# Graph-network kernel: lower exponentials in PSUM by head, a ring of six upper blocks, score rows from TensorE, third layer finished tile by tile

## What was changed

The third layer adds bias, PReLU and residual to each tile as its sum arrives, takes mean and variance with bn_stats and bn_aggr, and ScalarE writes the normalised tiles in four parts. The combined attention weights are computed during the GCN stage. Score rows, before transposed and broadcast through DRAM, come from a matmul whose stationary operand is the source score vector repeated in 128 columns; it runs before the products, and the products alternate with the first penalties. In the loop the lower exponentials go to three PSUM banks by head, the upper ones to a ring of six blocks instead of three, VectorE's min/max runs once per head, and the two sets of sum banks become one.

```diff
+PARTS2 = ((0, 8), (8, 16), (16, 22), (22, NT))
+ROOTS2 = 3
...
-            root_of_variance(nc, act, M["var_ready"], M["std_ready"], M["stats"], 4)
+            for n, (lo, hi) in enumerate(PARTS2):
+                act.wait_ge(M["var_ready"], ROOTS2 + n + 1)
+                nc.scalar.activation(scale[:, 0, lo:hi], scale[:, 0, lo:hi], ACT.Sqrt).then_inc(M["std_ready"], 1)
+                act.wait_ge(scaled, n + 1)
+                for t in range(lo, hi):
+                    ins = nc.scalar.activation(M["h"][:, t, :], M["x"][:, t, :], ACT.Relu, bias=scale[:, 1, t:t + 1],
+                                               scale=scale[:, 0, t:t + 1])
+                ins.then_inc(normed, 1)
...
-            with v.Fori(0, NT // 2) as i:
-                for b in range(2):
-                    v.wait_ge(summed, i * 2 + (b + 1))
-                    nc.vector.tensor_copy(agg[:, bass.ds(i * 2 + b, 1), :], aps[b][:, :].unsqueeze(1)).then_inc(taken, 1)
-            v.wait_ge(summed, NT)
-            link(nc.vector.tensor_copy(agg[:, NT - 1, :], aps[0][:, :]))
-            v.wait_ge(taken, NT - 1)
-            full = [P, NT, F]
-            x, h = M["x"][:, :, :], M["h"][:, :, :]
-            link(nc.vector.tensor_tensor(agg[:, :, :], agg[:, :, :], bcast(M["vec"][:, B2, :].unsqueeze(1), full), ALU.add))
-            link(nc.vector.tensor_scalar(xc[:, :, :], agg[:, :, :], 0.0, M["prelu"][:, 0:1], ALU.min, ALU.mult))
-            link(nc.vector.scalar_tensor_tensor(xc[:, :, :], agg[:, :, :], 0.0, xc[:, :, :], ALU.max, ALU.add))
-            link(nc.vector.tensor_tensor(x, x, xc[:, :, :], ALU.add))
-            layer_norm(nc, v, link, M["var_ready"], M["std_ready"], h, x, xc[:, :, :], sq[:, :, :], M["stats"], nth=4)
+
+            def finish(n, lo, hi):
+
+                nc.vector.tensor_scalar(scale[:, 0, lo:hi], mv[:, lo:hi, 1], EPS, None, ALU.add).then_inc(M["var_ready"], 1)
+                v.wait_ge(M["std_ready"], ROOTS2 + n + 1)
+                link(nc.vector.reciprocal(scale[:, 0, lo:hi], scale[:, 0, lo:hi]))
+                nc.vector.scalar_tensor_tensor(scale[:, 1, lo:hi], mv[:, lo:hi, 0], -1.0, scale[:, 0, lo:hi], ALU.mult,
+                                               ALU.mult).then_inc(scaled, 1)
+
+            for t in range(NT):
+                x, y, p = M["x"][:, t, :], agg[:, t, :], xc[:, t, :]
+                v.wait_ge(summed, t + 1)
+                nc.vector.tensor_tensor(y, aps[t % 2][:, :], M["vec"][:, B2, :], ALU.add).then_inc(taken, 1)
+                v.wait_ge(taken, t + 1)
+                link(nc.vector.tensor_scalar(p, y, 0.0, M["prelu"][:, 0:1], ALU.min, ALU.mult))
+                link(nc.vector.scalar_tensor_tensor(p, y, 0.0, p, ALU.max, ALU.add))
+                link(nc.vector.tensor_tensor(x, x, p, ALU.add))
+                link(nc.vector.bn_stats(bn[:, t, :], x))
+                link(nc.vector.bn_aggr(mv[:, t, :], bn[:, t, :]))
+                for n, (lo, hi) in enumerate(PARTS2):
+                    if t == hi - 1:
+                        finish(n, lo, hi)
...
+            sp.dma_start(w4[:, 0:2 * F], A["L3_gnn_gat_w"][:, :]).then_inc(w4_in, 16)
+            for n, name in enumerate(("L3_gnn_att_src", "L3_gnn_att_dst")):
+                sp.dma_start(att[:, 2 * n:2 * n + 2, :].rearrange("p h f -> p (h f)"),
+                             A[name].rearrange("h f -> (h f)").partition_broadcast(P)).then_inc(w4_in, 16)
...
+            v.wait_ge(w4_in, 48)
+            for n in range(4):
+                link(nc.vector.tensor_tensor(scratch[:, :], w4[:, n % 2 * F:n % 2 * F + F], att[:, n, :], ALU.mult))
+                link(nc.vector.tensor_reduce(w4[:, 2 * F + n:2 * F + n + 1], scratch[:, :], AX.X, ALU.add))
+            link(nc.vector.tensor_copy(M["score"][:, :, :], bcast(w4[:, 2 * F:2 * F + 2].unsqueeze(2), [P, 2, P])))
...
+        RING = 6
...
-        low = M["h"][:, :, :].rearrange("p t f -> p (t f)")[:, 0:2 * H * 512].rearrange("p (r a c) -> p r a c", r=2, a=H)
-        scratch = part[:, 0, :]
+        halves = [M[n][:, :, :].rearrange("p t f -> p (t f)")[:, 0:RING // 2 * H * 512].rearrange("p (r a c) -> p r a c", r=RING // 2, a=H)
+                  for n in ("hT", "h")]
+        up = lambda n: halves[n % RING // (RING // 2)][:, n % (RING // 2), :, :]
...
-        aps = [[ps(f"aps{n}{k}", [P, 512], F32) for k in range(3)] for n in range(2)]
+        aps = [ps(f"aps{k}", [P, 512], F32) for k in range(3)]
+        low = [ps(f"low{k}", [P, 512], F32) for k in range(3)]
...
-            sp.wait_ge(at_copied, 1)
-            sp.dma_start(D["rows"][0:H * NT, :], arow_s[:, :]).then_inc(row_out, 16)
-            sp.wait_ge(row_out, 16)
-            sp.dma_start(arow[:, :, :].rearrange("p h n -> p (h n)"),
-                         D["rows"][0:H * NT, :].rearrange("a n -> (a n)").partition_broadcast(P)).then_inc(row_in, 16)
...
-                nc.scalar.activation(haug[:, t, :, 0:F], aps[0][t % 2][:, 0:H * F].rearrange("p (h f) -> p h f", h=H), ACT.Copy)
-                nc.scalar.activation(acol[:, :, t], aps[0][t % 2][:, H * F:AW], ACT.Copy).then_inc(pr_taken, 1)
-            act.wait_ge(at_done, 1)
-            nc.scalar.activation(arow_s[:, :], aps[0][2][0:H * NT, 0:P], ACT.Copy).then_inc(at_copied, 1)
+                nc.scalar.activation(haug[:, t, :, 0:F], aps[t % 3][:, 0:H * F].rearrange("p (h f) -> p h f", h=H), ACT.Copy)
+                nc.scalar.activation(acol[:, :, t], aps[t % 3][:, H * F:AW], ACT.Copy).then_inc(pr_taken, 1)
...
-                if n >= 2:
-                    act.wait_ge(z_done, n - 1)
+                if n >= RING:
+                    act.wait_ge(mm_done, n - RING + 1)
                 for a in range(H):
-                    nc.scalar.activation(low[:, n % 2, a, 0:c], row[:, 1, a, :], ACT.Exp, bias=acol5[:, t, a:a + 1])
-                if n >= RINGS:
-                    act.wait_ge(mm_done, n - RINGS + 1)
-                for a in range(H):
-                    ins = nc.scalar.activation(up[:, n % RINGS, a, 0:c], row[:, 0, a, :], ACT.Exp, bias=acol[:, a, t:t + 1])
-                ins.then_inc(ex_done, 1)
-            root_of_variance(nc, act, M["var_ready"], M["std_ready"], M["stats"], 6)
+                    if H * n + a >= 3:
+                        act.wait_ge(z_done, H * n + a - 2)
+                    nc.scalar.activation(low[(H * n + a) % 3][:, 0:c], row[:, 1, a, :], ACT.Exp, bias=acol5[:, t, a:a + 1])
+                    nc.scalar.activation(up(n)[:, a, 0:c], row[:, 0, a, :], ACT.Exp, bias=acol[:, a, t:t + 1]).then_inc(ex_done, 1)
...
-            v.wait_ge(pr_taken, NT)
-            nc.vector.tensor_scalar(acol5[:, :, :], acol[:, 0:H, :].rearrange("p h t -> p t h"), 0.2, None, ALU.mult).then_inc(wv, 1)
-            v.wait_ge(row_in, 16)
+            for i in range(H * NTB):
+                a, k = divmod(i, NTB)
+                end = min(512 * k + 512, NT * P)
+                v.wait_ge(at_done, i + 1)
+                nc.vector.tensor_copy(arow[:, a, 512 * k:end], low[i % 3][:, 0:end - 512 * k]).then_inc(at_copied, 1)
+            v.wait_ge(at_copied, H * NTB)
...
+                if g == 0:
+                    v.wait_ge(pr_taken, NT)
+                    v.wait_ge(wv, 1)
+                    nc.vector.tensor_scalar(acol5[:, :, :], acol[:, 0:H, :].rearrange("p h t -> p t h"), 0.2, None,
+                                            ALU.mult).then_inc(wv, 1)
...
-                sums = lambda j, a: aps[g % 2][(j * H + a) // 3][:, (j * H + a) % 3 * (F + 1):(j * H + a) % 3 * (F + 1) + F + 1]
+                sums = lambda j, a: aps[(j * H + a) // 3][:, (j * H + a) % 3 * (F + 1):(j * H + a) % 3 * (F + 1) + F + 1]
...
-                v.wait_ge(ex_done, n + 1)
-                nc.vector.scalar_tensor_tensor(up[:, n % RINGS, :, 0:c], up[:, n % RINGS, :, 0:c], 1e38, low[:, n % 2, :, 0:c],
-                                               ALU.min, ALU.max).then_inc(z_done, 1)
-                if g and t == 4:
+                for a in range(H):
+                    v.wait_ge(ex_done, H * n + a + 1)
+                    nc.vector.scalar_tensor_tensor(up(n)[:, a, 0:c], up(n)[:, a, 0:c], 1e38, low[(H * n + a) % 3][:, 0:c],
+                                                   ALU.min, ALU.max).then_inc(z_done, 1)
+                if g and t == 3:
                     divide(g - 1)
...
-            pe.wait_ge(wv, 1)
-            for t in range(NT):
-                if t >= 2:
-                    pe.wait_ge(pr_taken, t - 1)
-                nc.tensor.matmul(aps[0][t % 2][:, 0:AW], M["hT"][:, t, :], w[:, :], start=True, stop=True).then_inc(pr_done, 1)
-            pe.wait_ge(pr_taken, NT)
-            nc.tensor.transpose(aps[0][2][0:H * NT, 0:P], acol[:, 0:H, :].rearrange("p h t -> p (h t)"), M["ident"][:, :]).then_inc(at_done, 1)
-            pe.wait_ge(at_copied, 1)
+            for i in range(H * NTB):
+                a, k = divmod(i, NTB)
+                end = min(512 * k + 512, NT * P)
+                if i >= 3:
```

(87 more changed lines are left out.)

## The computation

```python
h = jnp.maximum(_layernorm(x, axis=-1), 0.0)
x = x + _L2_gnn_ref(h, W, bias, prelu_a, edge_weight, src, dst)   # third layer
h = jnp.maximum(_layernorm(x, axis=-1), 0.0)
x = x + _L3_gnn_ref(h, ...)                                       # fourth layer

# third layer
h = jnp.einsum('ni,oi->no', x, W)
out = segment_sum(edge_val[:, None] * h[edge_dst], edge_src) + bias
out = jnp.where(out >= 0, out, prelu_a[0] * out)

# fourth layer: GCN, layer norm, SiLU, then attention of two heads (GAT), layer norm, SiLU
h = (x @ W).reshape(num_nodes, heads, C)
a_src = jnp.sum(h * att_src, axis=-1)
a_dst = jnp.sum(h * att_dst, axis=-1)
e = a_src[src] + a_dst[dst]
e = jnp.where(e > 0, e, 0.2 * e)
m = segment_max(e, dst)
ex = jnp.exp(e - m[dst])
alpha = ex / segment_sum(ex, dst)[dst]
out = jnp.mean(segment_sum(h[src] * alpha[:, :, None], dst), axis=1) + b
```

## Baseline

| what | before |
|---|---|
| time, median of 3 runs | 4653.65 us (4649.42 to 4658.85) |
| profiled execution, its own time | 4649.46 us |
| its span in the trace | 4647.7 us |
| granted TensorE clock, mean | 0.85 of full speed |
| busy: TensorE / VectorE / ScalarE / GpSimd | 3405.5 / 3456.9 / 1195.4 / 2536.8 us |
| third layer, its whole-array passes at the end | 3721.1 to about 3755 us |
| attention: first transposes; first step; last matmul | 3967; 4034; 4597 us |

### Profiler output for the unedited kernel

One profiled execution on the slowest core, in us unless ns is written; L12 is line 12 of the kernel. 1 busy time (PEld: TensorE's weight loads), 2 busy tenths in 40 slices (PEclk: granted clock), 3 DMA queues, 4 the chain that ended last, 5 costly groups with the idle time before them and its releaser, 6 DMA issues. The chain is left out here.

```text
span 4647.7 us, 91827 instructions
## 1 busy us (share of the span) xinstructions
PE 3405.5 (73%) x26044; PEld 2896.9 (62%) x26048; DVE 3456.9 (74%) x11784; ACT 1195.4 (26%) x2341; POOL 2536.8 (55%) x2323
## 2 busy tenths in 40 slices
PE   3555454452599999969789999999986967467663
PEld 2322222221388888934689999999986867266663
DVE  9888888885666666754689999999983032599986
ACT  0000000000111111123011334456660000377774
POOL 1677777776277777700677776655510000167784
PEclk9655556556799999989899999999998989699997
DMA  2000000000733333447223444445543756344421
GB/s 76 3 3 3 3 3 3 3 3 3 89 76 76 75 75 74 77 134 305 84 78 88 117 128 140 143 149 165 160 142 121 249 171 197 114 142 129 124 88 40
DMA packets 379098, 447.92 MB, mean 96 GB/s; under 512 B 77486, under 2 KB 309816, under 8 KB 374579
## 3 DMA queue, kind: packets, MB, share of 16 engines
q1 hardware_dynamic: 310707, 352.19, 24.0%
q0 software_dynamic: 68096, 91.43, 9.7%
HBM read 273.05 MB, written 170.36 MB: 95 GB/s over the span
## 5 line engine op out<-in xcount | busy, mean ns | idle before, releaser
L1144 POOL DMA_INDIRECT p_rows<-nodes,index x784 | 792.2, 1010 | 615.9 <-DMA p_releases<-releases 237.4
L390 POOL DMA_INDIRECT records<-stage,pos x784 | 775.8, 990 | 362.3 <-issue 238.1
L1771 POOL TENSOR_TENSOR hT<-hT,gat_cnt 128x1024 f32<-128x1024 f32 (+2 forms) x175 | 414.7, 2381 | 789.8 <-DVE hT L1691 789.8
L498 PE MATMUL rank_ps<-oh_cell,rest 128*128 128x328 bf16 x784 | 348.8, 447 | 500.7 <-DVE lin L433 499.3
L1239 PE MATMUL p_banks<-p_weighted_src,p_one_dst 128*128 128x128 f32 x4480 | 667.9, 278 | 0.0
L841 POOL DMA_INDIRECT p_fetched<-nodes,p_index x560 | 540.8, 966 | 206.5 <-issue 164.1
L1247 PE MATMUL p_banks<-p_rows,p_weighted_dst 128*128 x4480 | 611.6, 281 | 32.7 <-issue 32.0
L1239 PEld LDWEIGHTS p_banks<-p_weighted_src,p_one_dst 128*128 128x128 f32 x4480 | 603.2, 194 | 14.9 <-issue 0.2
L1247 PEld LDWEIGHTS p_banks<-p_rows,p_weighted_dst 128*128 128x128 f32 x4480 | 554.4, 195 | 48.0 <-issue 46.0
L881 DVE TENSOR_SCALAR p_one_dst<-iota_f,p_stage 128x256 f32<-128x256 f32 x1120 | 382.4, 412 | 205.1 <-PE p_sums L956 204.2
L498 PEld LDWEIGHTS rank_ps<-oh_cell,rest 128*128 128x128 bf16 x784 | 103.6, 132 | 637.8 <-issue 570.4
(11 more groups left out here) (346 smaller groups left out, 5676.3 us busy)
## 6 DMA issues: line engine op xcount, KB each, us to landing
cells<-p_cell SPq DMA_DIRECT2D x325, 256.0 KB
nodes<-rt_y SPq DMA_DIRECT2D x25, 2048.0 KB, 6.2
l_adj<-cells SPq DMA_DIRECT2D x25, 1664.0 KB, 6.9
gcn_cnt<-cells SPq DMA_DIRECT2D x13, 3200.0 KB, 11.8
gat_cnt<-cells SPq DMA_DIRECT2D x60, 640.0 KB, 5.7
pen<-p_pen SPq DMA_DIRECT2D x325, 64.0 KB
gat_pen<-pen SPq DMA_DIRECT2D x60, 320.0 KB, 6.4
p_srcs<-src_rows SPq DMA_DIRECT2D x140, 128.0 KB, 3.1
```

The source lines that it names most:

```text
L390: nc.gpsimd.indirect_dma_start(D["records"][:, :], bass.IndirectOffsetOnAxis(ap=pos[b][:, k:k + 1], axis=0), stage[:, b, k, 0:NR], None).t ...
L498: nc.tensor.matmul(acc[k][:, :], M["rest"][0:P, 0:P], oh[:, (q - 1) % NG, k, :], start=False, stop=True, skip_group_check=True)
L1144: nc.gpsimd.indirect_dma_start(rows[:, k % RING, :], None, D["nodes1"][:, :], bass.IndirectOffsetOnAxis(ap=M["index"][:, k:k + 1], axis=0) ...
L1771: nc.gpsimd.tensor_tensor(up[:, n % RINGS, :, 0:c], up[:, n % RINGS, :, 0:c], bcast(cnt[:, b % RINGS, t % BLK:t % BLK + 1, 0:c], [P, H, c] ...
```

## Expected

The prediction had VectorE busiest in the attention loop (91%), with VectorE and ScalarE each needing about 2.6 us a step after the change. Savings of 29 + 15 + 70 + 17 = 131 us gave about 4522 us, range 4460 to 4585.

## Measured

Change in run time: -3.2%.

| what | before | after |
|---|---|---|
| time, median | 4655.89 us (4649.42 to 4658.85, 4 runs) | 4507.59 us (4500.00 to 4512.34, 4 runs) |
| ratio, 95% interval | | 0.9681 (0.9664 to 0.9698) |
| span of the profiled execution | 4647.7 us | 4501.2 us |
| granted TensorE clock, mean | 0.85 | 0.855 |
| third layer: last sum read, to the first transposes of the GCN stage copied | 3720.8 to 3755.7: 34.9 us | 3721.2 to 3726.5: 5.3 us |

The three stages save 29.6 + 24.4 + 92.6 = 146.6 us, which is the difference of the two spans, 146.5 us. The rest of the program is as long as before.

A forecast was written before the change was run, and what follows sets the result against it.

The forecast's parts named there:

- Third layer: End of the third layer: about 32 us of whole-array passes done tile by tile under the sums, about 4 us left; saves 29 us.
- Stage before the loop: ScalarE's 36.1 us wait before the attention loop: score rows from TensorE start before the products, products overlap the maxima; saves 15 us.
- Full steps: Attention loop: a step falls from about 3.45 to 2.9 us; 125 steps save 70 us.
- half min/max: VectorE in the loop: 512 columns with one operand in PSUM take about 0.67 us, a step 1.33, 0.58 us less.
- smaller groups: Attention loop, groups outside the 125 full steps: save 17 us, mostly the last, where the ring of three holds ScalarE.
- GpSimd's 2.66 us: GpSimd in the loop: its 2.66 us should fall too; no size given.
- coupling: Full step: VectorE and ScalarE each need about 2.6 us; coupled, with more handovers and one set of sum banks, 2.9.
- The ring of six: Last smaller group of the loop: the ring of three holds ScalarE there; part of the 17 us for smaller groups.
- The way to the other side: Loop: single sum banks hold TensorE, three PSUM buffers stall ScalarE; step 3.9 us, loop loses 60 us, 4670 us; slower: 0.03.

## Review

### Why the prediction was right, and where its sizes were off

The change made the kernel 148 us faster (4655.9 to 4507.6 us), where 4522 us was forecast, with 4460 to 4585 us as the range. The main cause is that VectorE's min/max (the larger of the upper and the lower exponential) no longer has both operands in SBUF. Before, it could not run beside GpSimd's multiply, so in a full attention step the two stood in line, 2.36 + 1.09 us and the handovers, about 3.5 us; with the lower exponentials in PSUM both run at once, and the mean full step is 2.83 us. The changed kernel with only those exponentials put back in SBUF took 4636.2 us, 128.6 us more. About 54 of the 148 us come from outside the loop.

**Third layer, 29 us forecast: right.** The forecast put the work of the whole-array passes, tile by tile, under the sums. The passes behind the last sum are gone; the stretch fell from 34.9 to 5.3 us, 29.6 us.

**Stage before the loop, 15 us forecast: mis-sized.** It saved 24.4 us (66.4 to 42.0 us). The forecast let score rows from TensorE start before the products, let the products overlap the maxima, and counted 15 us because 14 matmuls of 512 columns were added. The first maximum came 16.6 us after the first transposes were copied, where it had come after 41.4 us. Gone from the way to it are the wait for the attention weights and their combining (to 3978.3), the 17.5 us of products and the 12.8 us that VectorE waited for score rows from DRAM; what was put in, score matmuls and their copies to SBUF, took 11.7 us (3943.1 to 3954.8). The 25 products ran from 3953.9 to 3971.8 under the maxima. TensorE's granted clock was higher too: before, the first 6.1 us of the products ran at 0.52 of full speed, about the lower level (1.2 GHz), after 6.3 us of idle time, and the rest at 1.00 (2.4 GHz); after, the score matmuls run straight ahead of the products and both are at 1.00. But the products took 17.9 us from first to last against 17.5, and they are off the way to the first maximum, so their clock did not bring the gain.

**Full steps, 70 us forecast: right in direction and near in size.** A half min/max was forecast at 0.67 us from the maxima, which also have one operand in PSUM, and took 0.68. The step was forecast to go from 3.45 to 2.9 us and went from 3.47 to 2.83 on average, which is 80 us over 125 steps. The forecast had the smaller groups at 17 us, mostly the last: the last saved 11.6 us and the first 0.6. With the whole loop put back as it was the kernel took 4601.6 us, so the loop is worth 94.0 us; 70 + 17 had been forecast for it.

**The mechanism was only half seen.** The forecast read 1.91 us as the price of two SBUF operands, and expected GpSimd's 2.66 us to fall without saying why. The min/max alone takes 1.22 us and the multiply alone 2.36; what both means had on top was time in which one stood still for the other. In the trace before, 97 of the 98 full min/max instructions issued during a multiply end 1.05 to 1.12 us behind it. With the old loop and the multiply cut to a quarter of its columns, so that part of the work is left out, the same min/max took 1.23 us on average instead of 1.91. That the step came out near the forecast is not luck alone: the forecast added up what VectorE and ScalarE would have to do in a step (about 2.6 us each) and put 0.3 us on it for coupling, which holds whatever made the step long before. No row stood behind the 0.3 us.

**The ring of six** was credited with most of the 17 us of the smaller groups, as what held ScalarE there. With a ring of three (and the divide one step earlier, which that needs) the changed kernel took 4543.5 us, so the ring is worth 35.9 us. By the traces, which put it at 41.6 us, 7.1 us of it are in the last group and about 32 us in the full steps, where the forecast gave it nothing of its own. It is worth that only once min/max and multiply can overlap: with the exponentials in SBUF it was worth 16.9 us.

**The way to the other side was real but small.** The forecast's risk was that one set of sum banks holds TensorE until each divide, and that three PSUM buffers make ScalarE wait for VectorE. TensorE waits 46.7 us for divides in the changed loop. With the exponentials in SBUF, giving the second set back saved 15.9 us. With them in PSUM it was not tried: two sets, three banks of exponentials and two for transposes are eleven banks, where both kernels use eight. What that costs in the changed kernel stays open. ScalarE waits 32.6 us in the full steps for VectorE to free a lower buffer; before, with two whole buffers in SBUF, it was 47.9 us.

**What was not foreseen:** the new form of the loop, by head and with one set of sum banks, is worse than the old one while the operand is in SBUF. At a ring of three it took 4653.1 us against 4601.6, 51.5 us more. The PSUM operand pays for that as well: 51.5 - 109.6 (operand to PSUM) - 35.9 (ring of six) = -94.0 us, the loop's gain. So the 109.6 and 128.6 us of the operand are measured in the new form of the loop, where the loss is larger; what PSUM alone would bring in the old form was not run. In the kernel with the ring of six, 15.9 us of such a loss went away with the second set of banks; 18.7 us more than the old loop remained with the handover by head, by elimination only.

### What to carry to other kernels

Where VectorE and GpSimd both work on SBUF in a pipelined loop, look in the timeline at the end times: if the one always ends a fixed time after the other's end, they do not overlap, and busy shares of 91% and 73%, which count the waiting as work, hide it. Moving one of two operands to PSUM ended that here (109.6 to 128.6 us), and it was worth more than a deeper ring. A deeper ring and finer handovers are tried after the engines can overlap: the same ring of six was worth 16.9 us before that and 35.9 us after.

### What the runs showed of the hardware

- Waiting for the other engine is recorded as the instruction's own duration, on both engines: the min/max of 1024 columns reads 2.18 us in the timeline of before and 1.22 us in that of the kernel with a quarter of the multiply. The multiply of 1024 columns takes 2.41 us at most in the changed loop; before, 40 of 125 took 3.1 to 3.5 us.
- Splitting such an instruction did not shorten the wait here: with a ring of three, two halves in SBUF held VectorE 2.45 us a step (1.22 us each), one whole 1.91 us. The two kernels also differ in their sum banks.
- ScalarE's exponential of 512 columns took 0.68 us into PSUM and 0.71 us into SBUF. The Trainium skill calls PSUM the faster destination for ScalarE (ScalarE: Activation LUTs, Step-by-step: what each stage is for); the runs agree, by 0.03 us.
